# Two gated local-attention layers as one pipeline of eight chunks, with another split of the softmax work between the engines

### Which function is being tuned?

```python
def _layer(x, wqkv, qs, ksc, wo, lg, lb, w1, b1, w2, b2):
    h = shift_token(x)                      # the second half of the features comes from the token before
    q, k, v = jnp.split(h @ wqkv, 3, axis=-1)           # 8 heads of 64
    ...
    q = l2norm(q) * qs
    k = l2norm(k) * ksc
    q, k = rotary_xpos(q, k)
    o = local_attention(q, k, v)
    ...
    x = x + o @ wo
    h = shift_token(x)
    ...
    h = (h - mu) / jnp.sqrt(var + 1e-05) * lg + lb
    a, g = jnp.split(h @ w1 + b1, 2, axis=-1)           # 682 hidden features each
    return x + (a * jax.nn.gelu(g, approximate=False)) @ w2 + b2

def local_attention(q, k, v):               # windows of 128, each looks at itself and the one before
    ...
    sim = jnp.einsum('bhwid,bhwjd->bhwij', bq, bk)      # bq is q * 8.0
    mask = (i < j) | (i > j + WINDOW) | (j == -1)
    sim = jnp.where(mask, -jnp.finfo(sim.dtype).max, sim)
    attn = jax.nn.softmax(sim, axis=-1)
    return jnp.einsum('bhwij,bhwjd->bhwid', attn, bv)

for l in range(2):
    x = _layer(x, wqkv[l], q_scale[l], ...)
```

### What was edited?

Both layers become one phase of eight chunks, so that the first front half of the second layer runs beside the last back half of the first. The weights of the second layer are loaded within the pipeline, each matrix after its last use by the first layer; the small vectors of both layers (38 loads instead of 23) are all loaded at the start. The mask product leaves TensorE: VectorE adds the mask to the scores, scales by -8, writes that to SBUF and takes its minimum, in one instruction for each half of a slot, and ScalarE's exponential reads SBUF. GpSimd multiplies by the reciprocals. The copies of the transposed probabilities alternate between ScalarE and VectorE. Transposes come three slots after the scores instead of two, weighing five instead of four, and the contraction is spread one product to each of twelve slots instead of two blocks of six. The probabilities and their transposes use the tile of the raw projections, with four buffers instead of three.

```diff
+TOP = 3.0e38
...
-NLOADS = 23
+NLOADS = 38
 WPC = CH // WIN
 SLOTS = WPC * PAIRS
-CONTRACT_AT = (1, SLOTS + 1)
+TURN, WEIGH = 3, 5
+FINISH_AT = (HT1 + 1, 2 * HT1 + 1)
...
-        PB = 3
+        PB = 4
...
-        probs = s.sb("probs", [P, PB, 2, 2 * WIN])
-        probs_t = s.sb("probs_t", [P, PB, 4, WIN])
+        probs = raw[:, 0:PB, :].rearrange("p n (h k) -> p n h k", h=2)
+        probs_t = raw[:, PB:2 * PB, :].rearrange("p n (i q) -> p n i q", i=4)
...
-            body(0, None)
+            body(0, 0, None, 0)
             with eng.Fori(1, NCH) as c:
-                body(c, c - 1)
-            body(None, NCH - 1)
+                body(c, 0, c - 1, 0)
+            body(NCH, 1, NCH - 1, 0)
+            with eng.Fori(NCH + 1, LAYERS * NCH) as c:
+                body(c, 1, c - 1, 1)
+            body(None, 1, LAYERS * NCH - 1, 1)
...
             for dst, src, kw in loads:
-                sp.dma_start(dst, src, **kw).then_inc(w_in, 16)
-            assert len(loads) == NLOADS
-            for c in range(NCH):
+                sp.dma_start(dst, src, **kw).then_inc(small_in, 16)
+            load_wo(0)
+            load_w1(0)
+            load_w2(0)
+            for c in range(LAYERS * NCH):
                 if c:
                     sp.wait_ge(qk_done, UNITS * c)
-                sp.dma_start(table[:, :, :], cst["tables"][:, :, c * CH:(c + 1) * CH]).then_inc(table_in, 16)
+                sp.dma_start(table[:, :, :], cst["tables"][:, :, c % NCH * CH:(c % NCH + 1) * CH]).then_inc(table_in, 16)
+                if c == NCH:
+                    sp.wait_ge(mid_done, DT * NCH)
+                    load_wo(1)
...
-            if l + 1 < LAYERS:
-                sp.wait_ge(v_copied, WPC * NCH)
-                sp.dma_start(wqkv[:, :, :], a["L1_ffn_wqkv"][l + 1].rearrange("(k p) n -> p k n", p=P)).then_inc(qkv_in, 16)
-                sp.wait_ge(qkv_in, 16)
+                if c == NCH - 1:
+                    sp.wait_ge(v_copied, WPC * NCH)
+                    sp.dma_start(wqkv[:, :, :], a["L1_ffn_wqkv"][1].rearrange("(k p) n -> p k n", p=P)).then_inc(qkv_in, 16)
+                if c == NCH:
+                    sp.wait_ge(back_full, BACK * (NCH - 1) + BACK_Y)
+                    load_w1(1)
+                    sp.wait_ge(back_full, BACK * NCH)
+                    load_w2(1)
...
+                if j == 0 and isinstance(c, int) and c == NCH:
+                    pe.wait_ge(qkv_in, 16)
...
-                    pe.wait_ge(exped, SLOTS * c + u - 1)
+                    pe.wait_ge(masked, 2 * (SLOTS * c + u - 1))
+                if u == 0 and isinstance(c, int):
+                    pe.wait_ge(v_zero, 2 * (c // NCH + 1))
                 if u == 1:
                     pe.wait_ge(qk_done, UNITS * (c + 1))
-                mask = cst["mask_first"] if first and w == 0 else cst["mask"]
                 bank = st(u)
-                for h in range(2):
-                    pe.matmul(bank[:, h, :], cst["ident_b"][:, :], mask[:, 0:2 * WIN], start=True, stop=True)
                 for h in range(2):
                     head = slice(h * DH, (h + 1) * DH)
                     last = pe.matmul(bank[:, h, :], qr[head, m, w * WIN:(w + 1) * WIN], kr[head, m, w * WIN:(w + 2) * WIN],
-                                     start=False, stop=True, skip_group_check=True)
+                                     start=True, stop=True)
                 last.then_inc(st_full, 1)
...
-            def contract(c, m):
-                back_free(pe, c, BACK_Y + m)
-                pe.wait_ge(gated, HT1 * (c + 1))
-                for j in range(HT1):
-                    n = hid_rows(j)
-                    last = pe.matmul(back[:, m, :], w2[0:n, j, m * P:(m + 1) * P], hid[0:n, j, :], start=j == 0, stop=j == HT1 - 1)
-                last.then_inc(back_full, 1)
-
-            def body(f, b):
+            def contract(c, l, m, j):
+                if j == 0:
+                    back_free(pe, c, BACK_Y + m)
+                    pe.wait_ge(gated, HT1 * (c + 1))
+                    pe.wait_ge(w2_in, 32 * (l + 1))
+                n = hid_rows(j)
+                last = pe.matmul(back[:, m, :], w2[0:n, j, m * P:(m + 1) * P], hid[0:n, j, :], start=j == 0, stop=j == HT1 - 1)
+                if j == HT1 - 1:
+                    last.then_inc(back_full, 1)
...
-                    for u in range(SLOTS + 4):
+                    for u in range(SLOTS + WEIGH):
                         if u < SLOTS:
                             scores(f, u)
-                        if u >= 4:
-                            weigh(f, u - 4)
-                        if 2 <= u <= SLOTS + 1:
-                            turn(f, u - 2)
-                        if b is not None and u in CONTRACT_AT:
-                            contract(b, CONTRACT_AT.index(u))
+                        if u >= WEIGH:
+                            weigh(f, u - WEIGH)
+                        if TURN <= u < SLOTS + TURN:
+                            turn(f, u - TURN)
+                        if b is not None and u < DT * HT1:
+                            contract(b, lb, *divmod(u, HT1))
...
-                    for u in range(SLOTS + 4):
+                    for u in range(SLOTS + WEIGH):
                         if u < SLOTS:
-                            act.wait_ge(negged, SLOTS * f + u + 1)
-                            if u >= PB or not first:
-                                act.wait_ge(tp_full, SLOTS * f + max(u - PB + 1, 0))
+                            act.wait_ge(masked, 2 * (SLOTS * f + u + 1))
                             if u >= 4 or not first:
                                 act.wait_ge(inverted, SLOTS * f + u - 3)
                             for h in range(2):
-                                last = act.activation(probs[:, u % PB, h, :], st(u)[:, h, :], ACT.Exp, scale=QK_SCALE,
-                                                      bias=neg[:, u % 4, h:h + 1], accum_out=den[:, u % 4, h:h + 1])
+                                last = act.activation(probs[:, u % PB, h, :], probs[:, u % PB, h, :], ACT.Exp, scale=-1.0,
+                                                      bias=low[:, u % 4, h:h + 1], accum_out=den[:, u % 4, h:h + 1])
                             last.then_inc(exped, 1)
-                        if u >= 4 and (u - 4) % PAIRS == PAIRS - 1:
-                            w = (u - 4) // PAIRS
-                            act.wait_ge(av_done, SLOTS * f + u - 3)
+                        if u >= WEIGH and (u - WEIGH) % PAIRS == PAIRS - 1:
+                            w = (u - WEIGH) // PAIRS
+                            act.wait_ge(av_done, SLOTS * f + u - WEIGH + 1)
                             act.activation(o[:, :, w * WIN:(w + 1) * WIN], ov[:, :, :], ACT.Copy).then_inc(o_copied, 1)
-                        if 2 <= u <= SLOTS + 1:
-                            t = u - 2
+                        if TURN <= u < SLOTS + TURN and (u - TURN) % 2 == 0:
+                            t = u - TURN
                             act.wait_ge(tp_full, SLOTS * f + t + 1)
-                            if t >= PB or not first:
-                                act.wait_ge(av_done, SLOTS * f + max(t - PB + 1, 0))
-                            act.activation(probs_t[:, t % PB, :, :], tp[:, :, :], ACT.Copy).then_inc(pt_copied, 1)
+                            if t >= PB:
+                                act.wait_ge(av_done, SLOTS * f + t - PB + 1)
+                            act.activation(probs_t[:, t % PB, :, :], tp[:, :, :], ACT.Copy).then_inc(pt_copied[0], 1)
...
+                    for u in range(SLOTS + WEIGH):
                         if u < SLOTS:
+                            mask = cst["mask_first"] if isinstance(f, int) and u < PAIRS else cst["mask"]
                             dve.wait_ge(st_full, SLOTS * f + u + 1)
-                            dve.reduce_max(mx[:, u % 4, :], st(u), AX.X).then_inc(maxed, 1)
-                            dve.wait_ge(maxed, SLOTS * f + u + 1)
-                            dve.tensor_scalar(neg[:, u % 4, :], mx[:, u % 4, :], -QK_SCALE, None, ALU.mult).then_inc(negged, 1)
+                            if u >= PB:
+                                dve.wait_ge(tp_full, SLOTS * f + u - PB + 1)
+                            dve.sem_inc(masking, 1)
+                            for h in range(2):
+                                dve.tensor_tensor_reduce(probs[:, u % PB, h, :], st(u)[:, h, :], mask[:, 0:2 * WIN], scale=-QK_SCALE,
+                                                         scalar=TOP, op0=ALU.add, op1=ALU.min,
+                                                         accum_out=low[:, u % 4, h:h + 1]).then_inc(masked, 1)
                         if 1 <= u <= SLOTS:
                             t = u - 1
                             dve.wait_ge(exped, SLOTS * f + t + 1)
+                            if t >= 4 or not first:
+                                dve.wait_ge(p_normed, SLOTS * f + max(t - 3, 0))
```

(92 more changed lines are left out.)

90 lines of the change are left out of this document (48 added, 42 removed).

### What does the profiler show before the change?

How to read it: one execution, slowest core, us unless ns; L and a number is a source line. 1 busy time by engine, 2 the same in 40 slices (tenths; PEclk the granted TensorE clock), 3 DMA queues, 4 the chain that set the end, 5 groups by cost and what they waited for, 6 DMA issues and landing times. The chain is left out here.

```text
span 2517.4 us, 30177 instructions
## 1 busy us (share of the span) xinstructions
PE 2228.3 (89%) x10524; PEld 1104.2 (44%) x10524; DVE 1412.0 (56%) x2486; ACT 1057.1 (42%) x1821; POOL 1151.4 (46%) x592
## 2 busy tenths in 40 slices
PE   6999999999797979999999977699999768999997
PEld 3444444443455624444444423344344324444443
DVE  5566666673587546666667613645546324646352
ACT  2344444444462224444444422445454225445341
POOL 1478888898001107888888941320303020302201
PEclk8999999999798989999999988799999989999998
DMA  2000000000400000000000032110101030101100
GB/s 85 1 5 9 9 9 5 9 9 13 130 1 26 1 0 1 9 9 10 9 5 9 10 132 67 42 33 19 50 8 50 0 89 29 43 9 42 29 4 34
DMA packets 54321, 66.47 MB, mean 26 GB/s; under 512 B 19763, under 2 KB 30392, under 8 KB 54200
## 3 DMA queue, kind: packets, MB, share of 16 engines
q1 hardware_dynamic: 50940, 63.27, 8.3%
q10 hardware_dynamic: 3260, 1.64, 0.2%
HBM read 37.48 MB, written 10.49 MB: 19 GB/s over the span
## 5 line engine op out<-in xcount | busy, mean ns | idle before, releaser
L501 POOL TENSOR_TENSOR att_psum_p<-att_probs,att_psum_p 128x1024 f32<-128x1024 f32 (+1 forms) x342 | 810.8, 2371 | 103.6 <-ACT att_probs L544 62.5
L597 DVE TENSOR_REDUCE att_mx<-att_ring 128x1 f32<-128x400 f32 (+1 forms) x1024 | 527.6, 568 | 342.1 <-PE att_ring L668 341.1
L544 ACT ACTIVATE att_probs<-att_st 128x1024 f32<-128x1024 f32 (+1 forms) x416 | 416.6, 1023 | 385.4 <-PE att_st L691 292.8
L709 PE MATMUL att_av<-att_probs,att_v 128*64 128x512 f32 (+1 forms) x1664 | 401.1, 606 | 0.0
L668 PE MATMUL att_ring<-att_k_hi,att_q_hi 64*128 64x400 f32 (+1 forms) x1024 | 271.2, 421 | 52.7 <-DVE att_q_lo L584 28.7
L668 PEld LDWEIGHTS att_ring<-att_k_hi,att_q_hi 64*128 64x128 f32 x1024 | 139.7, 186 | 249.7 <-DVE att_mx L597 125.0
L691 PE MATMUL att_st<-att_q_hi,att_kd_hi 64*128 64x512 f32 (+1 forms) x832 | 196.7, 426 | 2.2 <-ACT att_v L536 1.4
L1492 PE MATMUL l_back<-l_hn,l_w 128*128 128x512 f32 (+1 forms) x384 | 177.5, 607 | 13.8 <-DVE l_hn L1645 12.8
L691 PE MATMUL att_st<-att_q_lo,att_kd_hi 64*128 64x512 f32 (+1 forms) x832 | 182.1, 396 | 0.0
L709 PEld LDWEIGHTS att_av<-att_probs,att_v 128*64 128x64 f32 (+1 forms) x1664 | 103.0, 137 | 178.4 <-issue 151.6
L691 PE MATMUL att_st<-att_q_hi,att_kd_lo 64*128 64x512 f32 (+1 forms) x832 | 180.9, 395 | 0.0
(11 more groups left out here) (214 smaller groups left out, 3261.4 us busy)
## 6 DMA issues: line engine op xcount, KB each, us to landing
l_t_sin<-l_raw SPq DMA_DIRECT2D x256, 64.0 KB, 2.0
o_scratch<-att_o_sb SPq DMA_DIRECT2D x32, 256.0 KB, 2.4
l_table<-in_c_rotary_dram SPq DMA_DIRECT2D x8, 1024.0 KB, 5.5
fold_o<-o_scratch SPq DMA_DIRECT2D x4, 1024.0 KB, 6.7
out_o<-o_scratch SPq DMA_DIRECT2D x4, 1024.0 KB, 10.4
all_wqkv<-in_L_ffn_wqkv_dram SPq DMA_DIRECT2D x2, 1536.0 KB, 6.5
l_w<-in_L_ffn_w_dram SPq DMA_DIRECT2D x2, 1364.0 KB
load_xin<-in_x_dram SPq DMA_DIRECT2D x4, 512.0 KB, 9.2
```

The costliest lines, as they stand in the source:

```text
L501: pool.tensor_tensor(psum_p[0:rows, g % 2, :, :], probs[0:rows, n % PBUFS, :, :], a[0:rows], ALU.add).then_inc(summed, 1)
L544: act.activation(probs[0:rows, n % PBUFS, :, :], st[0:rows, n % 2, :, :], ACT.Exp, scale=DH ** -0.5).then_inc(exped, 1)
L597: dve.reduce_max(mx[:, g % 2, 4 * h + u, t:t + 1], ring[:, (r + h) % RINGS, 0:MCOLS[t][1]], AX.X).then_inc(ring_read, 1)
L709: last = pe.matmul(av[halves[h], :], v[0:rows, kt, cols], probs[0:rows, n % PBUFS, h, :], start=kt == 0, stop=kt == KT - 1)
```

### What were the times without the change?

| what | value |
|---|---|
| median of 3 runs | 2520.52 us (2518.13 to 2522.26) |
| the profiled execution, its time | 2519.25 us |
| its span on the core | 2517.4 us |
| mean granted TensorE clock, share of full speed | 0.953 |
| TensorE busy | 2228.3 us (89%) |
| VectorE busy | 1412.0 us (56%) |
| ScalarE busy | 1057.1 us (42%) |
| GpSimd busy | 1151.4 us (46%) |
| VectorE maximum of a slot, L1688, 128x512 from PSUM | 128 times, mean 691 ns |
| ScalarE exponential of a slot's half, L1604, 128x256 | 256 times, mean 469 ns |
| GpSimd rotary products and sums, L1728 and L1731, 128x512 | 64 times each, mean 1269 and 1316 ns |

### What was expected?

The prediction took TensorE to bound the kernel where the change acts. From 2520.5 us it subtracted 46 for the seam and 36 for the mask products and added 8 for loads: about 2447 us, range 2428 to 2472.

### What happened to the run time?

The edit saved 2.7% of the run time.

The changed kernel takes 2451.77 us (median of 4, 2449.95 to 2453.96) against 2519.53 us before (median of 4): a ratio of 0.973, with a 95% interval of 0.9713 to 0.9747, or about 68 us less. The profiled execution took 2453.96 us, with a span of 2452.2 us and a mean granted TensorE clock of 0.955. TensorE is busy 2191.9 us of it (89%), VectorE 1356.2 us, ScalarE 1032.9 us and GpSimd 1282.4 us.

The account below looks back on a forecast made before the run.

Parts of the forecast that it names:

- the seam: Between the two gated layers: the 154.0 us drain and fill becomes a steady 108.1 us chunk, giving back about 46 us.
- The masks: Softmax slots: mask products leave TensorE, 0.31 us x 16 slots x 8 chunks is 40 us, of which 36 counted.
- Spreading the contraction moves work but removes none: Softmax slots of the gated layers: distributing contraction products over the slots was expected to save no time.
- The slot should stay with TensorE, at 1.72 us: Softmax slot: TensorE still bounds it after the mask products go, 2.03 - 0.31 = 1.72 us.
- VectorE and GpSimd were rightly cleared: Softmax slot: VectorE needs about 0.9 us for two fused halves, 0.2 reciprocal, 0.35 copy; GpSimd, 1.3 us for 128x512, fits.
- The loads: Start of the gated layers: 15 more small loads ahead of the first table load cost 8 us.
- The reloads inside the pipeline: Weight reloads within the merged pipeline have most of a chunk to land and were given no price.

### Why was the prediction right in its total, and where its steps failed?

The prediction was 2447 us with a range of 2428 to 2472; the kernel took 2451.8 us. In the two traces the span falls by 65.2 us: the step over the seam becomes a steady one of the old kind (-45.9), seven steps get 4.6 us shorter (-32.3), the first gated chunk is 2.7 us shorter once its table is there, and against that the first load of the gated layers starts 2.8 us later, the table is used 11.5 us later behind it, and the end after the last output product is 1.5 us longer.

**The main cause is the seam.** The prediction priced it at 46 us, as a drain and fill of 154.0 us that becomes a step of 108.1 us. The trace after shows 103.5 us at that place. With the new softmax kept and only the two layers separated again, the step over the seam was 155.8 us against 103.5 us, and the whole kernel took 2491.6 us, 39.8 us more than merged (the step's 52.3 us, less 7.1 us by which its first output product came earlier, with 19 fewer loads ahead of it, and some 5 us: the end was 1.8 us shorter, and the rest is scatter between executions, as the two profiled ones lie 43.6 us apart). This step of the prediction was right. Not all of the 46 us was waiting: in that step TensorE's granted clock was 0.88 of full speed, and its products kept it busy for 113.7 us instead of 101.2 us. Over the merged seam the clock was full.

**The masks: right in size, wrong in mechanism.** The prediction took 0.31 us for a slot's two mask products, multiplied by 128 slots and kept 36 of the 40 us. Measured are 32.3 us over seven steps and 2.7 us in the first chunk, 35 us in all. That the two agree is luck: the products were priced too high, and a gain from spreading the contraction, which the prediction had put at nothing, made up for it. Three steps behind that number failed:

- The price of a slot's two mask products was read from their start to the start of the scores, 0.31 us. With these products put back alone, a slot grew by 0.22 us (2.67 to 2.89) and the kernel by 26.7 us. The other 0.1 us belongs to the scores and stayed: a contraction product takes 0.86 us to the start of the masks, and 0.95 us to the start of the scores once the masks are gone. The Trainium skill's page "TensorE: Matmul & The Clock Gate", section "Back-to-back issue gap", gives 262 cycles at 2.4 GHz from one isolated product of 256 columns to the next; an estimate from that page for two of them is 0.218 us. The trace agrees: these slots ran at full clock and show 0.22 us.
- "Spreading the contraction moves work but removes none" was wrong. With the contraction back in two blocks of six products and the mask products still gone, the kernel took 2471.5 us, and a step from output product to output product 106.9 us instead of 103.5. Four kinds of step can be set side by side: 108.8 us with mask products and contraction in blocks, 106.9 with the mask products gone, 107.0 with the contraction spread, 103.5 with both changes. Singly the two give 1.9 and 1.8 us, together 5.3. Part of that excess is the clock: with the masks gone and the contraction in blocks, four of seven steps ran about 4 us at 1.2 GHz, behind a wait of 2.06 us. Against the steps that kept the full clock, 106.1 us, removing the masks gives about 2.6 us (from 108.7), and the two changes together still give more than their sum. The other parts of the softmax change gain nothing by themselves: 108.8 us against the 108.1 us of the kernel before.
- "The slot should stay with TensorE, at 1.72 us" was wrong where no contraction product stands in it: its products take 1.81 us, and with a wait of 0.35 us in about every second slot it takes 2.01. One slot had been read for all: in a steady step of the kernel before, TensorE already waited 4.1 us for two of ScalarE's copies. VectorE and GpSimd were rightly cleared (the fused half takes 422 ns, GpSimd's normalisation 1039 ns), but ScalarE's program order was not asked about. Its copy of old transposes stands behind exponentials that need this slot's scores, and TensorE's next transposes need the copy. With the contraction in blocks, moving the copy ahead of the exponentials took the kernel from 2471.5 to 2457.3 us. It halved the wait behind the first block (2.06 to 1.07 us), and the clock stayed full; in the middle of a chunk four slots took 8.3 us either way, as TensorE then waited for ScalarE's copy of the weighed output. In the changed kernel a spread contraction product of about 0.9 us stands in twelve of the sixteen slots, and TensorE's waits for these two copies in a steady step fall from 4.9 us with blocks to 2.8 us. This is how the removed mask products became time.

**The loads: right in kind, too small.** The prediction gave 8 us for the issue of 15 more small loads. There are 19 more, as the 23 loads before included four weight transfers; that the issue grew by only 7.4 us, from 16.3 to 23.6, is because others were issued faster than before (five bias loads took 2.4 us instead of 5.2). From the first load to the use of the table the start took 34.2 us instead of 22.8. The other 4.1 us were not in the sum: the four weight transfers now stand right ahead of the table and not ahead of the small loads, and the table is ready 10.6 us after its issue instead of 6.5. With the two layers separated again and only 19 small loads, but the weights still right ahead of the table, the table was ready 11.2 us after its issue. With the second layer's small loads and the weights moved behind the first chunk's rotation, ScalarE did not wait for the table and the kernel took 2436.5 us, 15.2 us less than the changed kernel.

**The reloads inside the pipeline** were given no price, and show none: the two steps over and behind the seam are 103.5 us like the others.

What stays open: the phases ahead of the gated layers end up to 6 us apart in traces of kernels that differ only behind them, and the end is 1.5 us longer; neither was looked into.

### What carries over to other kernels?

A drain and a fill between two like pipelines cost what the step over them takes beyond a steady step; read it from one product that every chunk has. Before crediting the removal of an instruction on the bounding engine, follow the other engines' program orders: part of the freed time turns into a wait if a copy stands behind work that belongs to a younger slot, and independent products spread over the slots give it back; a swapped order gives back some of it and can move the wait to the next copy. Count the loads of either kernel by what they carry, and look at what stands right ahead of the one that is waited for. What a pipeline loads early for later use should be issued behind the first transfer that something waits for.

### What did the runs show of the hardware?

- A single wait of TensorE of about 2 us could cost more than itself. With the contraction in blocks, the granted clock fell to 1.2 GHz for about 4 us behind a wait of 2.06 us in four of seven like steps, and these took at least 1.1 us more than those with the full clock (107.2 us against 106.1). In three steps with a wait of 1.98 to 2.06 us at the same place it did not fall, and why is not shown.
- The marginal price of a short bf16 product among fp32 ones is less than its distance to the next start: 0.22 us against 0.31 us for two of 128x256. The scores that follow, with 64 rows for each head, start about 0.1 us late behind whatever precedes them: transposes take 0.49 us to the start of masks or of a contraction product, and 0.59 us to that of the scores. Why is not shown.
- VectorE's fused add, scale and minimum from PSUM takes 422 ns for 128x256, and two of them start 0.35 us apart (1734.63 and 1734.98), so a slot needs about 0.77 us and not the 0.9 us of the prediction.
- GpSimd's product of 128x512 with a broadcast factor takes 1039 ns, where its other products and sums of that size take 1270 and 1316 ns.
